# Cross attention, batch norm and an RWKV block: weight fetches, score banks, batch norm steps and the first spread of v rearranged

## The diff under test

The six small weights go through ScalarE's queue instead of the sync queue, and the first pair's projection, its activations and its scores are put ahead of or between the products of the small weights; there are 5 opening warm-up matmuls instead of 8, and each later set of two stands elsewhere. The scores go round three PSUM banks, with the loop written out over six pairs instead of two; the attention output uses two halves of one bank. The fetches of the second layer's weights are cut smaller, and each waits until a given pair's data has landed. The batch norm block is dissolved into the RWKV block: chunk 0 gets its batch norm bias later, behind its layer norm, since a constant per row doesn't change a layer norm over that row. The first spread of v is sent as even columns and then odd columns, 16 DMAs in place of 8. The last two stores count on a semaphore of their own.

```diff
-WARM_0, WARM_1, WARM_A, WARM_B, WARM_C, WARM_D = 8, 2, 2, 2, 6, 17
+WARM_0, WARM_1, WARM_A, WARM_B, WARM_C, WARM_D = 5, 2, 2, 2, 6, 17
 ...
+        def score_bank(k, e):
+
+            return ps_f[(2 * k + e) % 3]
 ...
-        ps_f, ps_t, ps_av = [pb("ps_f0"), pb("ps_f1")], [pb("ps_t0"), pb("ps_t1")], [pb("ps_av0"), pb("ps_av1")]
+        ps_f, ps_t, ps_av = [pb(f"ps_f{i}") for i in range(3)], [pb("ps_t0"), pb("ps_t1")], pb("ps_av")
 ...
-            for dst, src in ((wg, d["Wg"]), (wzT, d["WzT"]), (bg, d["bg"]), (bz, d["bz"]), (bth, d["bth"]),
-                             (bph[2 * CI:4 * CI, :], d["bph"])):
-                sp.dma_start(dst[:, :], src).then_inc(s_w, 16)
-
-            sp.wait_ge(s_zero, 3)
+            sp.wait_ge(s_zero, 2)
             for b in range(2):
                 sp.dma_start(bd_th[C * b:C * b + C, CI * b:CI * b + CI], d["WthT"]).then_inc(s_bd, 16)
                 sp.dma_start(bd_ph[C * b:C * b + C, CI * b:CI * b + CI], d["WphT"]).then_inc(s_bd, 16)
+            load_pair(1, 1)
             sp.dma_start(ident, d["cst"][:, C_ID, :]).then_inc(s_cst, 16)
-            load_pair(1, 1)
 ...
-            pool.wait_ge(s_xin[1], 64)
-
-            for dst, src in ((t["cst"][:, ONES:ID, :], d["cst"][:, C_ONES:C_ID, :]), (t["vec"], d["vec"]), (t["bnv"], d["bnv"]), (t["wsq"][:, 0:WO], d["wsq"][:, 0:WO]), (t["wsq"][:, FK:], d["wsq"][:, FK:]), (t["w1"][:, :, 0:5 * MIX], d["w1"]),
-                             (t["dw1"], d["dw1"]), (t["s0"], d["s0"]),
-                             (t["prev1"], d["prev1"]), (t["prev0"], d["prev0"])):
+
+            def after_pair(pi):
+                pool.wait_ge(s_xin[pi % 2], 32 * (pi // 2 + 1))
+
+            for i, (dst, src) in enumerate(((t["cst"][:, ONES:ID, :], d["cst"][:, C_ONES:C_ID, :]), (t["vec"], d["vec"]), (t["bnv"], d["bnv"]), *((t["wsq"][:, w], d["wsq"][:, w]) for w in range(8) if w != WO),
+                             (t["w1"][:, :, 0:5 * MIX], d["w1"]),
+                             (t["dw1"], d["dw1"]), *((t["s0"][:, h], d["s0"][:, h]) for h in range(2)),
+                             (t["prev1"], d["prev1"]), (t["prev0"], d["prev0"]))):
+                after_pair(max(3, i + 1))
 ...
+            after_pair(17)
 ...
+                after_pair(18 + e // 2)
 ...
-                wait(pe, s_exp, pi * 2)
-                tp = thph[p]
+                wait(pe, s_exp, pi * 2 - 1)
+                tp = thph[k % 2]
 ...
-                wait(pe, s_wy, pi - 1)
+                wait(pe, s_wy, pi)
 ...
+            pe.wait_ge(s_bd, 64)
+            body(-2, 0)
             pe.wait_ge(s_w, 16 * 6)
             pe.wait_ge(s_bgb, 1)
             pe.wait_ge(s_zero, 4)
-            nc.tensor.matmul(ps_gz[0:C, 0:C], wg[:, :], wzT[:, :], start=True, stop=True)
-            nc.tensor.matmul(ps_gz[C:2 * C, 0:C], wg[:, :], wzT[:, :], start=True, stop=True)
-            nc.tensor.matmul(ps_proj[:, 0:C], bgb[:, :], wzT[:, :], start=True, stop=False)
-            nc.tensor.matmul(ps_proj[:, 0:C], ones[0:1, :], bz[:, :], start=False, stop=True).then_inc(s_wc, 1)
+            nc.tensor.matmul(ps_t[0][0:C, 0:C], wg[:, :], wzT[:, :], start=True, stop=True)
+            nc.tensor.matmul(ps_t[0][C:2 * C, 0:C], wg[:, :], wzT[:, :], start=True, stop=True)
+            nc.tensor.matmul(ps_t[1][:, 0:C], bgb[:, :], wzT[:, :], start=True, stop=False)
+            nc.tensor.matmul(ps_t[1][:, 0:C], ones[0:1, :], bz[:, :], start=False, stop=True).then_inc(s_wc, 1)
+            warm(WARM_1)
+            scores(0, 0)
             pe.wait_ge(s_wcs, 3)
-            pe.wait_ge(s_bd, 64)
             warm(WARM_1)
-            pe.wait_ge(s_wcs, 3)
-            pe.wait_ge(s_bd, 64)
-            for n in range(-2, 5):
-                if n == 0:
-                    pe.wait_ge(s_cst, 16)
-                body(n, n % 2)
-            with pe.Fori(5, PAIRS - 3, 2) as n:
-                body(n, 1)
-                body(n + 1, 0)
+            values(0, 0)
+            proj(1, 1)
+            pe.wait_ge(s_cst, 16)
+            values(1, 1)
+            proj(2, 0)
+            warm(WARM_1)
+            for n in range(1, 5):
+                body(n, n)
+            with pe.Fori(0, TURNS) as turn:
+                for k in range(5, 11):
+                    body(turn * 6 + k, k)
 ...
+            for dst, src in ((bth, d["bth"]), (bph[2 * CI:4 * CI, :], d["bph"]), (wg, d["Wg"]), (wzT, d["WzT"]), (bg, d["bg"]), (bz, d["bz"])):
+                act.dma_start(dst[:, :], src).then_inc(s_w, 16)
+            act.wait_ge(s_w, 16 * 6)
+            theta_phi(0, 0)
 ...
+                if h == 0 and isinstance(n, int) and n == 0:
+                    for q, landed in ((0, v_first), (1, v_spread[0])):
+                        for i in range(S):
+                            sp.dma_start(vb[0][i:P:S, q:S:2, :], v[0][q:P:2, :]).then_inc(landed, 16)
+                    return
 ...
+            half = cst[:, HALF, :]
+            pe.wait_ge(t["s_late"], 16 * LATE)
+            warm(WARM_A)
+            pe.wait_ge(s_loc, 1)
+            nc.tensor.matmul(abank[0][:, 0:2], half, mv[:, 0:2], start=True, stop=True).then_inc(s_mean, 1)
+            warm(WARM_B)
+            pe.wait_ge(s_dev, 4)
+            nc.tensor.matmul(abank[1][:, 0:2], half, mv[:, 4:6], start=True, stop=True).then_inc(s_var, 1)
             warm(WARM_D)
 ...
+            def first_bias():
+                act.wait_ge(zn_ready, TILES)
+                nc.scalar.activation(wyz[:, 0:TILES, :], wyz[:, 0:TILES, :], ACT.Identity, bias=t["bnb"][:, 0:1]).then_inc(z0_biased, 1)
 ...
+                a_xn(n + 1)
                 a_bias(n + 2)
-                a_xn(n + 1)
                 state_column(n + 1, 0, 0)
                 a_tanh(n + 1)
+                first_bias()
 ...
-            a_bias(0)
             a_norm(0)
+            act.wait_ge(s_par, 3)
 ...
-                dve.wait_ge(x_biased, n + 1)
+                dve.wait_ge(x_biased, n)
 ...
-                dve.wait_ge(v_spread[h], n * 16 * S + 16 * S)
+                if isinstance(n, int) and n == 0 and (h, q) == (0, 0):
+                    dve.wait_ge(v_first, 16 * S)
+                else:
+                    dve.wait_ge(v_spread[h], n * 16 * S + 16 * S)
 ...
-            a_z(0)
+            nc.vector.bn_aggr(mv[:, 0:2], t["stats"][:, :, :].rearrange("p a s -> p (a s)")).then_inc(s_loc, 1)
+            dve.wait_ge(s_mean, 1)
+            nc.vector.tensor_copy(mv[:, 2:3], abank[0][:, 0:1]).then_inc(s_dev, 1)
+            dve.wait_ge(s_dev, 1)
+            nc.vector.tensor_tensor(mv[:, 3:4], mv[:, 0:1], mv[:, 2:3], ALU.subtract).then_inc(s_dev, 1)
+            dve.wait_ge(s_dev, 2)
+            nc.vector.tensor_tensor(mv[:, 5:6], mv[:, 3:4], mv[:, 3:4], ALU.mult).then_inc(s_dev, 1)
+            dve.wait_ge(s_dev, 3)
+            nc.vector.tensor_tensor(mv[:, 4:5], mv[:, 1:2], mv[:, 5:6], ALU.add).then_inc(s_dev, 1)
+            dve.wait_ge(s_var, 1)
+            nc.vector.tensor_scalar(mv[:, 6:7], abank[1][:, 0:1], EPS, None, ALU.add).then_inc(s_ve, 1)
+            dve.wait_ge(s_pw, 1)
+            dve.wait_ge(t["s_late"], 16 * LATE)
+            nc.vector.tensor_tensor(t["bna"][:, :], mv[:, 6:7], t["bnv"][:, 0:1], ALU.mult).then_inc(s_par, 1)
+            dve.wait_ge(s_par, 1)
+            dve.wait_ge(x_in, 16)
+            first = wyz[:, 0:TILES, :]
+            nc.vector.scalar_tensor_tensor(first, first, t["bna"][:, 0:1], xr_in[:, :, :], ALU.mult, ALU.add).then_inc(z_ready, 1)
+            nc.vector.tensor_tensor(mv[:, 7:8], mv[:, 2:3], t["bna"][:, :], ALU.mult).then_inc(s_par, 1)
             a_zm(0)
 ...
+            dve.wait_ge(s_par, 2)
+            nc.vector.tensor_tensor(t["bnb"][:, :], t["bnv"][:, 1:2], mv[:, 7:8], ALU.subtract).then_inc(s_par, 1)
 ...
-        norm_params(nc, sem, t)
```

More of the change, by code:

```diff
@@ L26 @@
 QUADS = B // 4
+TURNS = (PAIRS - 8) // 6
 NB = 8
@@ L32 @@
 L1 = L + 1
-LATE = 32
+LATE = 38
 HH = H // 2
@@ L144, in _ @@
         def _(pool):
-            for m, value in ((ones, 1.0), (bd_th, 0.0), (bd_ph, 0.0), (bd_gz, 0.0)):
+            for m, value in ((bd_th, 0.0), (bd_ph, 0.0), (ones, 1.0), (bd_gz, 0.0)):
                 nc.gpsimd.memset(m[:, :], value).then_inc(s_zero, 1)
@@ L208, in values, with scores @@
                 mm.then_inc(s_gz, 1)
-            def scores(pi, p):
+            def scores(pi, k):
                 wait(pe, s_thph, pi * 2 + 2)
-                wait(pe, s_exp, pi * 2)
-                tp = thph[p]
+                wait(pe, s_exp, pi * 2 - 1)
+                tp = thph[k % 2]
                 for i in range(2):
@@ L217, in scores @@
                         r = CI * e
-                        mm = nc.tensor.matmul(ps_f[e][:, T * i:T * i + T], tp[r:r + CI, T + P * i:T + P * i + P],
+                        mm = nc.tensor.matmul(score_bank(k, e)[:, T * i:T * i + T], tp[r:r + CI, T + P * i:T + P * i + P],
                                               tp[r:r + CI, 0:T], start=True, stop=True)
@@ L240, in attend @@
                         r = C * e
```

(111 more changed lines are left out.)

## What the kernel has to compute

```python
# layer 0: cross attention over T = 256 columns, C = 64 channels, CI = 32
g_x   = einsum('oc,bct->bto', Wg, x) + bg
theta = einsum('oc,bct->bot', Wtheta, x) + btheta[None, :, None]
phi   = einsum('oc,bct->bot', Wphi, ctx) + bphi[None, :, None]
y     = einsum('bij,bjo->bio', softmax(einsum('bci,bcj->bij', phi, theta), -1), g_x)
w_y   = einsum('oc,btc->bot', Wz, y) + bz[None, :, None]
mean, var = w_y.mean((0, 2)), w_y.var((0, 2))          # over all batches
x = gamma * (w_y - mean) * rsqrt(var + eps) + beta + x
# layer 1: RWKV, L = 64 tokens, E = 256, H = 32 heads of S = 8
xn = layernorm(x) ; sx = token_shift(xn, ctx[:, 1])
x5 = xn + sx * (maa_stack + low_rank(tanh((xn + sx * maa_x) @ maa_w1)))   # five mixes
w = exp(-exp(time_decay + tanh(x5_w @ decay_w1) @ decay_w2))
r, k, v, g = x5_r @ Wr.T, x5_k @ Wk.T, x5_v @ Wv.T, silu(x5_g @ Wg.T)
# scan over the tokens, state s of 8 x 8 per head:
#   out_t = r_t (u * k_t v_t + s) ; s = k_t v_t + w_t * s
x = x + groupnorm(out) * g @ Wo.T
xn2 = layernorm(x) ; sx2 = token_shift(xn2, ctx[:, 0])
x = x + sigmoid(xr @ ffn_Wr.T) * (relu(xk @ ffn_Wk.T) ** 2 @ ffn_Wv.T)
```

## The kernel as it stood

| | before |
|---|---|
| median of 3 runs | 730.25 us (729.62 to 730.59) |
| profiled execution | 732.31 us, span 730.5 us |
| mean granted TensorE clock | 0.965 |
| PE busy | 635.5 us (87%), 2704 matmuls |
| DVE busy | 637.0 us (87%) |
| ACT busy | 362.0 us (50%) |
| POOL busy | 262.1 us (36%) |
| chain that ended last | DVE 31%, PE 18%, issue 16%, POOL 4%, ACT 3%, DMA 2% |

### One profiled run, no edit

The page is one execution under the profiler, slowest core; times in us unless marked ns, Lnnn a source line. Parts: engine busy times, 40 slices in busy tenths (PEclk is TensorE's granted clock), DMA queues, the critical chain, the costliest instruction groups (busy, mean ns, idle before and its releaser), DMA issues.

```text
span 730.5 us, 9667 instructions
## 1 busy us (share of the span) xinstructions
PE 635.5 (87%) x2704; PEld 351.7 (48%) x2704; DVE 637.0 (87%) x1001; ACT 362.0 (50%) x799; POOL 262.1 (36%) x189
## 2 busy tenths in 40 slices
PE   7789999997996778999889899989988989995796
PEld 5466666665542223444435445344443534533365
DVE  2489999995467999999999999999999999979954
ACT  3468888882233317245444644625554472451343
POOL 1850000000002765636337355453733536452000
PEclk9689999999998997999999999999999999998799
DMA  2711222220066056053432705515161360560000
GB/s 64 217 45 57 57 59 63 64 59 3 28 132 127 1 115 144 1 115 79 95 64 51 172 0 115 131 41 114 55 119 40 75 144 0 115 133 12 0 30 29
DMA packets 38332, 54.18 MB, mean 74 GB/s; under 512 B 4643, under 2 KB 21187, under 8 KB 38179
## 3 DMA queue, kind: packets, MB, share of 16 engines
q1 hardware_dynamic: 36882, 50.46, 31.1%
q0 software_dynamic: 1424, 3.43, 1.5%
HBM read 16.13 MB, written 4.19 MB: 28 GB/s over the span
## 4 chain that ended last, share of the span: by engine, by line
DVE 31%; PE 18%; issue 16%; POOL 4%; ACT 3%; DMA 2%; SPq 1%; DVEq 1%; ACTq 0%; POOLq 0%
DVE state L1423 13%; PE ps_a L794 4%; PE ps_a L823 3%; DVE x L1386 3%; PE ps_c L880 2%; DMA vb<-v 2%; POOL state L685 2%; DVE state L1410 2%; PE ps_a L806 2%; DVE st L1354 2%; POOL x L690 1%; DVE sx L1520 1%; SPq L630 1%; DVE sx L1501 1%; PE ps_att L860 1%
## 5 line engine op out<-in xcount | busy, mean ns | idle before, releaser
L690 POOL TENSOR_TENSOR x<-x,xn 128x1024 f32<-128x1024 f32 x35 | 87.5, 2502 | 199.2 <-DVE x L1386 199.2
L1423 DVE TENSOR_TENSOR_SCAN state<-ps_w,state 128x512 f32<-128x512 f32 x128 | 145.8, 1200 | 0.7
L794 PE MATMUL ps_a<-x,wsq 128*128 128x512 f32 x256 | 118.2, 602 | 5.9 <-ACT xn L1124 3.0
L685 POOL TENSOR_TENSOR state<-vb,k 128x2016 f32<-128x2016 f32 x23 | 107.3, 4664 | 23.7 <-DMA vb<-v 15.6
L1428 DVE TENSOR_TENSOR vb<-state,r 128x2048 f32<-128x2048 f32 x32 | 96.6, 3018 | 1.7
L794 PEld LDWEIGHTS ps_a<-x,wsq 128*128 128x128 f32 x256 | 47.5, 192 | 65.9 <-issue 52.3
L823 PE MATMUL ps_a<-mix_t,w 128*128 128x512 f32 x128 | 62.5, 610 | 15.6 <-DVE x L1386 9.6
L1386 DVE SCALAR_TENSOR_TENSOR x<-ps_a,vec,sx 128x512 f32<-128x512 f32 x80 | 57.2, 744 | 13.3 <-PE ps_a L823 12.0
L296 ACT ACTIVATE probs<-ps_f,negmax 128x256 f32<-128x256 f32 x128 | 59.1, 473 | 2.0 <-DVE negmax L345 1.2
L345 DVE TENSOR_REDUCE negmax<-ps_f 128x2 f32<-128x512 f32 x64 | 41.2, 686 | 7.9 <-PE ps_f L218 5.5
L823 PEld LDWEIGHTS ps_a<-mix_t,w 128*128 128x128 f32 x128 | 22.5, 189 | 50.8 <-DVE x L1386 17.3
(11 more groups left out here) (203 smaller groups left out, 1233.7 us busy)
## 6 DMA issues: line engine op xcount, KB each, us to landing
vb<-v SPq DMA_DIRECT2D x128, 256.0 KB, 5.8
x<-in_x SPq DMA_DIRECT2D x32, 128.0 KB, 2.1
c<-in_ctx SPq DMA_DIRECT2D x32, 128.0 KB, 2.1
x_chunk<-in_x SPq DMA_DIRECT2D x8, 512.0 KB, 7.4
out<-sx SPq DMA_DIRECT2D x7, 512.0 KB, 3.5
wsq<-in_wsq POOLq DMA_DIRECT2D x1, 1024.0 KB, 5.4
wsq<-in_wsq POOLq DMA_DIRECT2D x1, 768.0 KB, 6.9
s<-in_s POOLq DMA_DIRECT2D x1, 512.0 KB, 7.9
```

Of the source, the lines that this page charges most:

```text
L685: nc.gpsimd.tensor_tensor(st[q][:, :, :, 1:L], src[:, :, :, 0:L - 1], wide(k[p][h][:, :])[:, :, :, 0:L - 1], ALU.mult).then_inc(kv_at(n, h ...
L690: nc.gpsimd.tensor_tensor(x5[j % 2][:, :, :], x5[j % 2][:, :, :], xn[:, :, 1:L1], ALU.add).then_inc(x5_ready, 1)
L794: mm = nc.tensor.matmul(bank[:, :], wsq[:, weight, c, P * o:P * o + P], src(c), start=(c == 0), stop=(c == EC - 1))
L1423: nc.vector.tensor_tensor_scan(row, w[h][:, :], row, 0.0, ALU.mult, ALU.add).then_inc(scanned, 1)
```

## Forecast, written ahead of the run

It took attention as paced by TensorE, with a slow opening. Terms 9.5 + 3.5 + 2.3 + 3.4 + 2.0 = 20.7 us, shaded by 1 us, gave 710.5 us, range 704 to 719 us.

## On the chip

Change in run time: -2.6%.

| | before | after |
|---|---|---|
| median | 730.16 us (729.62 to 730.59, 4 runs) | 710.47 us (708.64 to 713.74, 4 runs) |
| profiled execution | 732.31 us, span 730.5 us | 713.74 us, span 711.9 us |
| mean granted TensorE clock | 0.965 | 0.971 |

The ratio is 0.9736, with a 95% interval of 0.9699 to 0.9772: 19.7 us faster, 16.6 to 22.0 us by the interval. The prediction was 710.5 us.

A forecast was written before the change was run, and what follows sets the result against it.

The forecast's parts named there:

- 1 us shaded off: Whole kernel: the later chunks keep their code, so the summed 20.7 us should reach the end, shaded by 1 us.
- Fetches: Attention, 15 to 60 us: pacing the late weights' fetches removes their burst; 9.5 us back, after 5.4 us kept.
- the 14.9 us: Attention, 15 to 60 us: loss to the fetch burst, as 218 matmuls take 30.1 us at the later rate.
- The 5.4 us kept back: Attention: held back for GpSimd's reordering, moved to later pairs and slowing VectorE, and for a possible low clock at the opening.
- Three score banks: Attention pairs: the scores' wait on the second Exp goes, at most 0.21 us a pair; 3.5 us for some 22 pairs.
- Opening, with the first pair's projection and scores put ahead: Before the first row maximum, 4.7 us after the last weight-product copy: warm-up, values and one addition remain; saves about 2.3 us.
- Batch norm in the next block: Way to z and xn: block change 1.51 us, bias 1.15 us and second bias 1.05 us go, less an operation; 3.4 us.
- taking the second bias off the way to xn: Batch norm, way to xn: moving the second bias behind the turned rows takes off 1.05 us, most of its 1.14.
- First spread of v as even and then odd columns: VectorE's 2.31 us wait for spread v: with the even half landing first it starts once VectorE is free; 2.0 us.
- The feared way to the other side: Whole opening at half clock, VectorE sharing time with later GpSimd work, second pass delayed: 732 us; slower given 0.02.

## Looking back

### Why the prediction was right in its total, and wrong in the sizes of its terms

The kernel went from 730.16 to 710.47 us, 19.7 us, with 20.7 us forecast and 1 us shaded off. **The main cause is the attention stage, and in it two parts: the paced fetches (6.9 us alone; 5.9 us lost when the burst is put back) and the third score bank (4.46 us a pair before, 4.20 us after; 4.5 to 6.2 us lost when the two banks are put back).** The third bank alone, put into the kernel before, took 716.14 us, 14 us faster (8.5 to 19.4 us by the interval), more than its period can give; its runs lay 10 us apart, and the excess stays open. In the profiles attention, from the first pair to the last, went from 152.7 to 138.2 us; from there to VectorE's first product with v the time went from 54.6 to 48.8 us. No run leaves out the new opening or the moved batch norm alone, so these two terms rest on the two traces.

**Fetches, forecast 9.5 us: the mechanism was right, the size too large.** The forecast took 14.9 us as lost to the burst of fetches between 15 and 60 us, by the 218 matmuls there and the rate of the later pairs, and kept back 5.4 us for the reordering by GpSimd and a low clock at the opening. With the fetches paced and nothing else changed, 310 matmuls ran there: at that same rate the burst had cost 12.7 us, and the other 2.2 us were the opening's own. With all parts of the change in place, putting the burst back costs 10 us until the tenth pair. The two costs of the burst are seen in that trace: TensorE waited 7.2 us on two pairs' own data, and the granted clock behind that was 0.50, the lower of its two levels (1.2 of 2.4 GHz). The Trainium skill, "TensorE: Matmul & The Clock Gate", section "HAM oscillation — how this bites in real kernels", describes this pair of costs, a wait on a DMA and then matmuls at half clock; the trace agrees, with a wait of up to 5.9 us and then 0.50.

The mis-sized figure is thus the 14.9 us. The 5.4 us kept back were near: the granted clock was 1.00 over 15 to 60 us, but the reordering at its new place cost 5.1 to 7.0 us of attention, measured by leaving it out. It works in two steps. First, VectorE's scaling of the probabilities took 1.49, 1.06, 1.51 and 2.51 us in place of 0.62 us while GpSimd worked, 4.1 us in sum, while the row maxima, which read PSUM, kept their 1.27 us, and the statistics of VectorE, which read SBUF, their 0.42 us. The longest scaling started 0.3 us behind a GpSimd subtraction of 2.39 us and ended 0.4 us after it. Second, TensorE ran dry behind it (2.20 us busy of 4 from 106 to 110 us), and the granted clock was 0.61 and 0.54 over the next 8 us; by the starts of the pairs, 3.7 us went with the first step and 2.6 us with the second. The Trainium skill, "SBUF — State Buffer", section "SBUF: two separate sides", says that VectorE, for some of its operations (those in a two-port mode among them), and GpSimd share one pair of ports under an exclusive lock, held for the whole instruction, and that the other engine blocks; the two durations above agree, while no run shows in which mode the scaling ran. With pacing alone, where a pair takes 4.46 us, the same reordering made VectorE's scaling 3.6 us longer, but the pairs only 2.2 us, and the granted clock stayed at 1.00. With the burst put back, the reordering is over early, so the 10 us lost by the tenth pair shrink again when the kernel after meets its own reordering: over all pairs attention is 2.9 us longer than in the kernel after, and 4.8 us longer than in another profile with the same attention code. By the ratios of the runs the burst costs 5.9 us.

**Three score banks, forecast 3.5 us: too small.** The forecast took TensorE's wait on Exp, at most 0.21 us a pair, as all there was to gain, and counted 3.5 us for 22 pairs. The pair went from 4.46 to 4.20 us, 0.26 us, and with the two banks put back it was 4.45 us. The starts of TensorE's groups show where it lay: from the attention products to the next scores it took 1.29 us in the mean before and 1.02 us after, while from the projection to the attention products nothing was gained (0.64 and 0.65 us). The wait that the profile names is 0.21 us of that. In 22 pairs the 0.26 us make 5.7 us, and some 23 pairs of the kernel after are undisturbed. Part of it is given back where the reordering hits the tighter pairs: it costs 2.2 to 3.3 us with two banks and 4.6 to 6.3 us with three.

**Opening, with the first pair's projection and scores put ahead, forecast 2.3 us: near.** The first row maximum came 1.86 us sooner and the second pair 1.4 us. Of the 4.7 us between the last copy of the weight products and that maximum, 2.45 us are left, but the copies themselves come 0.36 us later, behind the first pair's activations.

**Batch norm in the next block, forecast 3.4 us: right in size, and in part by luck.** From the last statistics to the first activation of xn it took 15.98 us and takes 12.84 us, 3.1 us less. The block change of 1.51 us and the bias of 1.15 us on the way to z are gone from the path, as forecast. But the forecast also counted 1.05 us for taking the second bias off the way to xn, and that gave 0.15 us: xn waits for the turned rows from TensorE, which come at nearly the same time, and the bias had been hidden behind them. In its place two small operations of VectorE (0.38 us) and two fills left the way to z, so that z starts 0.19 us behind the operation that makes its scale and not 3.51 us.

**First spread of v as even and then odd columns, forecast 2.0 us: right.** With the spread whole again VectorE waited 2.29 us for it and the kernel ended 1.7 us later by the medians, though the runs of the two overlap. Behind that product the kernel with the spread whole took 511.7 us, and three kernels with the split spread 511.7 to 512.0 us; the profiled run of the kernel after took 513.4 us, with one stretch at a granted clock of 0.91.

The fetches gave less and the banks more than forecast, and that these made good for each other is luck: attention, forecast 15.3 us with the opening, gave 14.6 us. The feared way to the other side, a low clock all through the opening, was not seen; with two banks the first projection took 0.69 us a product and not 0.43 in the profiled run, the granted clock was 0.77 to 0.81 from 8 to 16 us, and its first pair came 2 us late.

### What to carry to other kernels

In a stage that two or three in-order engines pace together, the idle time that the profile names in front of one group need not be all that its removal gives (here 0.21 us named, 0.26 us gained a pair): measure the distance between the starts of the groups over several periods, since two neighbours can differ (4.18 and 4.22 us here), and count the periods that will be undisturbed after the change. Before counting a moved operation as a gain, look what its follower waits for besides it: the second batch norm bias took 1.14 us and moving it gave 0.15 us. Pace bulk fetches by the loop that needs the queue, but place the work that follows them as well: here GpSimd's reordering beside VectorE's scaling cost 2.2 us in the loop of 4.46 us and 4.6 to 6.3 us in the loop of 4.20 us, where TensorE ran dry and its clock fell. When two parts act in one stage, run each alone and each undone: here the two gave 6.9 and 14 us alone, more than the whole change of 19.7 us, and 5.9 and 4.5 to 6.2 us when undone.

### What the runs showed of the hardware

TensorE's low clock depends on the execution as well as on the code. The mean granted clock of single runs of the kernel before went from 0.974 (724.26 us) to 0.960 (734.76 us). The first projection took 0.43 us in one kernel and 0.69 us in another with the same code ahead of it, both at a granted clock that reads 1.00 up to 8 us; from 8 to 16 us it was then 0.77 and 0.81 in the slower one. In the batch norm steps, whose code is the same in all four, the granted clock stayed at 1.00 in the profile of the kernel after and fell in three others: to 0.61 and 0.53 over 8 us with the reordering left out, to 0.73 and 0.84 over 8 us with v spread whole, and to 0.61 over 4 us with two score banks. Savings ahead of such a place don't all arrive: 5.1 to 7.0 us saved in attention by leaving out the reordering were 2.7 us at the end by the medians and 3.7 us by the ratios. VectorE's scaling of two 128x256 tiles went from 0.62 us to as much as 2.51 us beside a GpSimd subtraction of 2.39 us, while its reductions from PSUM kept their 1.27 us.
